# Selective scan: the softplus correction and the running sum of y on TensorE, the store of y on ScalarE, six instead of seven of sixteen du*B products on GpSimd

### What is the reference?

```python
xs = cross_scan(xx)                        # 4 directions k, 256 channels d, 3136 places l
x_dbl = einsum('kcd,bkdl->bkcl', x_proj_w, xs)
dts, Bs, Cs = split(x_dbl, (8, 16, 16))
dts = einsum('kdr,bkrl->bkdl', dt_proj_w, dts)
delta = softplus(dts + dt_bias)
dbu = delta * u                            # u = xs
# 16 states per channel:
h_l = exp(delta_l * A) * h_(l-1) + dbu_l * B_l
y_l = sum over the 16 states of h_l * C_l  # + u * Dskip
y = cross_merge(ys)                        # the four directions are added up
```

### What does the change do?

- The correction and the last sum of softplus move from VectorE to TensorE: `prep` accumulates -(1+e) + 1 + e + total by matmuls with the negated identity, a row of ones and the identity. (1+e) goes to a new SBUF tile `one` instead of `prep`.
- The old y is added into `ps_y` by a matmul through the identity at the first state of a half-phase, and ScalarE copies `ps_y` to `y`, where VectorE added the two.
- `ON_POOL` has six states instead of seven, so VectorE multiplies du*B for ten states and TensorE spreads B for ten.
- The steps are put at other items.

```diff
--- before.py
+++ after.py
@@ -18,7 +18,7 @@
 LINES = HW // NCH
 CH = L // NCH
 HCH = CH // 2
-ON_POOL = (1, 3, 5, 7, 9, 11, 13)
+ON_POOL = (1, 4, 6, 9, 11, 14)
 
 
 SUB = 448
@@ -473,6 +473,9 @@
         stk = sb("stk", [96, 2, CH], BF16)
         decay = sb("decay", [P, CH])
         total = sb("total", [P, CH])
+        one = sb("one", [P, CH])
+        negative = sb("negative", [P, P])
+        ones_row = sb("ones_row", [1, WIDE], BF16)
         cs = sb("cs", [P, NST, CH])
         bs = sb("bs", [P, len(ON_POOL), CH])
         a = sb("a", [P, AR, CH])
@@ -489,7 +492,7 @@
         h_ready, state_saved = sem("h_ready"), sem("state_saved")
         g_ready, g_summed, y_added = sem("g_ready"), sem("g_summed"), sem("y_added")
         raw_ready, abs_ready, exp_ready, log_ready = sem("raw_ready"), sem("abs_ready"), sem("exp_ready"), sem("log_ready")
-        total_ready, one_ready, lost_ready = sem("total_ready"), sem("one_ready"), sem("lost_ready")
+        total_ready, one_ready = sem("total_ready"), sem("one_ready")
         sum_ready, du_ready, delta_ready = sem("sum_ready"), sem("du_ready"), sem("delta_ready")
         xd_ready, xs_ready, hi_ready, mid_ready = sem("xd_ready"), sem("xs_ready"), sem("hi_ready"), sem("mid_ready")
         less_hi, less_mid, stk_ready = sem("less_hi"), sem("less_mid"), sem("stk_ready")
@@ -539,8 +542,8 @@
             return a[:, dve_items(i) % AR, :], slot[:, i % 2, 0:CH]
 
         SPLITS = ((0, WIDE), (WIDE, CH))
-        RAW_AT, ABS_AT, LOG_AT, TOTAL_AT, ONE_AT, LOST_AT, DELTA_AT = 0, 1, 2, 3, 4, 5, 6
-        XD_AT, HI_AT, MID_AT, LOW_AT = 8, 9, 11, 13
+        RAW_AT, ABS_AT, LOG_AT, TOTAL_AT, ONE_AT, SUM_AT, DELTA_AT = 0, 1, 2, 3, 3, 5, 8
+        XD_AT, HI_AT, MID_AT, LOW_AT = 10, 10, 12, 14
 
         with nc.Block() as block:
 
@@ -573,6 +576,21 @@
                                       start=True, stop=True)
                     m.then_inc(raw_ready, 1)
 
+                def softplus_part(t, step):
+                    if step == 0:
+                        pe.wait_ge(total_ready, t + 1)
+                        pe.wait_ge(one_ready, t + 1)
+                    for lo, hi in SPLITS:
+                        if step == 0:
+                            pe.matmul(prep[:, lo:hi], negative[:, :], one[:, lo:hi], start=True, stop=False)
+                            m = pe.matmul(prep[:, lo:hi], ones_row[:, 0:P], ones_row[:, 0:hi - lo], start=False, stop=False)
+                        elif step == 1:
+                            m = pe.matmul(prep[:, lo:hi], w["ident"][:, :], decay[:, lo:hi], start=False, stop=False)
+                        else:
+                            m = pe.matmul(prep[:, lo:hi], w["ident"][:, :], total[:, lo:hi], start=False, stop=True)
+                    if step == 2:
+                        m.then_inc(sum_ready, 1)
+
                 def spread(i):
                     q, half, n = at(i)
                     if half == 0 and n < 2:
@@ -586,17 +604,23 @@
                     n = i % NST
                     pe.wait_ge(g_ready, i + 1)
                     if n == 0:
+                        q, half, _ = at(i)
                         pe.wait_ge(y_added, i // NST + 2)
+                        for j in range(2):
+                            pe.matmul(ps_y[:, j, 0:HCH], w["ident"][:, :], chunk_view(y, half, *chunk(q))[:, 7 * j:7 * j + 7, :],
+                                      start=True, stop=False)
                     for j in range(2):
                         m = pe.matmul(ps_y[:, j, 0:HCH], w["ident"][:, :], g[:, i % GR, j * HCH:(j + 1) * HCH],
-                                      start=(n == 0), stop=(n == NST - 1))
+                                      start=False, stop=(n == NST - 1))
                     m.then_inc(g_summed, 1)
 
-                pe.wait_ge(ones_set, 1)
+                pe.wait_ge(ones_set, 2)
                 project(0)
                 less(0, 0, hi_ready, less_hi)
                 less(1, 0, mid_ready, less_mid)
                 raw_delta(0)
+                for step in range(3):
+                    softplus_part(0, step)
                 spread(0)
                 for i in range(NI + SUM_LAG):
                     if i + 1 < NI and not pooled(i + 1):
@@ -606,6 +630,8 @@
                         t = 2 * q + half + 1
                         if n == RAW_AT and t < 2 * NQ:
                             raw_delta(t)
+                        if SUM_AT <= n < SUM_AT + 3 and t < 2 * NQ:
+                            softplus_part(t, n - SUM_AT)
                         if half == 0 and q + 1 < NQ:
                             if n == XD_AT:
                                 project(q + 1)
@@ -637,19 +663,17 @@
 
                 def softplus_exp(t):
                     act.wait_ge(raw_ready, t + 1)
-                    wait(act, lost_ready, t)
+                    wait(act, sum_ready, t)
                     act.activation(decay[:, :], prep[:, 0:CH], ACT.Abs).then_inc(abs_ready, 1)
                     act.wait_ge(abs_ready, t + 1)
                     act.activation(decay[:, :], decay[:, :], ACT.Exp, scale=-1.0).then_inc(exp_ready, 1)
 
                 def softplus_log(t):
                     act.wait_ge(exp_ready, t + 1)
-                    wait(act, sum_ready, t)
                     act.activation(total[:, :], decay[:, :], ACT.Ln, bias=1.0).then_inc(log_ready, 1)
 
                 def one_more(t):
-                    act.wait_ge(total_ready, t + 1)
-                    act.activation(prep[:, 0:CH], decay[:, :], ACT.Identity, bias=1.0).then_inc(one_ready, 1)
+                    act.activation(one[:, :], decay[:, :], ACT.Identity, bias=1.0).then_inc(one_ready, 1)
 
                 def keep_delta(t):
                     act.wait_ge(du_ready, t + 1)
@@ -672,6 +696,14 @@
                     end = CH - 1 if k < 2 else 0
                     act.wait_ge(h_ready, i + 1)
                     act.copy(state[:, k, half * NST + n:half * NST + n + 1], h[:, i % HR, end:end + 1]).then_inc(state_saved, 1)
+
+                def store_sums(ph):
+                    q, half = divmod(ph, 2)
+                    act.wait_ge(g_summed, NST * (ph + 1))
+                    v = chunk_view(y, half, *chunk(q))
+                    for j in range(2):
+                        m = act.copy(v[:, 7 * j:7 * j + 7, :], lines(ps_y[:, j, 0:HCH]))
+                    m.then_inc(y_added, 1)
 
                 copy_projection(0)
                 copy_mid(0)
@@ -691,6 +723,8 @@
                         continue
                     q, half, n = at(i)
                     t = 2 * q + half + 1
+                    if n == SUM_LAG and i > NST:
+                        store_sums(i // NST - 1)
                     if t < 2 * NQ:
                         if n == ABS_AT:
                             softplus_exp(t)
@@ -707,6 +741,7 @@
                             copy_mid(q + 1)
                         if n == LOW_AT:
                             copy_low(q + 1)
+                store_sums(2 * NQ - 1)
 
             @block.vector
             def _(dve):
@@ -715,31 +750,12 @@
                     dve.scalar_tensor_tensor(out=total[:, :], in0=prep[:, 0:CH], scalar=0.0, in1=total[:, :],
                                              op0=ALU.max, op1=ALU.add).then_inc(total_ready, 1)
 
-                def softplus_lost(t):
-                    dve.wait_ge(one_ready, t + 1)
-                    dve.scalar_tensor_tensor(out=prep[:, 0:CH], in0=prep[:, 0:CH], scalar=-1.0, in1=decay[:, :],
-                                             op0=ALU.add, op1=ALU.subtract).then_inc(lost_ready, 1)
-
-                def softplus_sum(t):
-                    dve.wait_ge(lost_ready, t + 1)
-                    dve.tensor_tensor(prep[:, 0:CH], total[:, :], prep[:, 0:CH], ALU.subtract).then_inc(sum_ready, 1)
-
                 def weigh_input(t):
                     q, half = divmod(t, 2)
                     dve.wait_ge(sum_ready, t + 1)
                     wait(dve, pool_dbu_ready, pool_items(NST * (t - 1)) if t >= 2 else 0)
                     dve.tensor_tensor(lines(du[:, half, :]), lines(prep[:, 0:CH]), chunk_view(u, half, *chunk(q)),
                                       ALU.mult).then_inc(du_ready, 1)
-
-                def add_sums(ph):
-                    q, half = divmod(ph, 2)
-                    dve.wait_ge(g_summed, NST * (ph + 1))
-                    dve.wait_ge(y_added, ph + 2)
-                    v = chunk_view(y, half, *chunk(q))
-                    for j in range(2):
-                        yy = v[:, 7 * j:7 * j + 7, :]
-                        m = dve.tensor_tensor(yy, yy, lines(ps_y[:, j, 0:HCH]), ALU.add)
-                    m.then_inc(y_added, 1)
 
                 def scale_input(i):
                     q, half, n = at(i)
@@ -770,28 +786,22 @@
 
                 for half in range(2):
                     dve.tensor_scalar(y[:, half, :], u[:, half, :], w["Dsum"][:, half:half + 1], None, ALU.mult).then_inc(y_added, 1)
```

(10 more changed lines are left out.)

### What does the profiler show before the change?

How to read it: one execution, slowest core, us unless ns; L and a number is a source line. 1 busy time by engine, 2 the same in 40 slices (tenths; PEclk the granted TensorE clock), 3 DMA queues, 4 the chain that set the end, 5 groups by cost and what they waited for, 6 DMA issues and landing times. The chain is left out here.

```text
span 12289.5 us, 120623 instructions
## 1 busy us (share of the span) xinstructions
PE 9698.2 (79%) x33920; PEld 5681.5 (46%) x33920; DVE 8778.9 (71%) x9319; ACT 5071.7 (41%) x9072; POOL 6332.2 (52%) x3944
## 2 busy tenths in 40 slices
PE   6777667777677776777759999898989799777777
PEld 2333333333333333333329999555555558334343
DVE  7999979999699996999961111272727281878878
ACT  4555445554355553555520000555646460312312
POOL 6999849999499994999940000000000000523523
PEclk8999989999799997999979999898989795676576
DMA  3333224333233331333310000000000003000000
GB/s 102 99 115 103 86 73 121 95 119 92 72 97 120 93 122 47 113 101 116 98 70 0 0 0 20 7 5 8 5 8 5 8 0 118 11 13 5 9 13 5
DMA packets 248697, 705.24 MB, mean 57 GB/s; under 512 B 28498, under 2 KB 36762, under 8 KB 243939
## 3 DMA queue, kind: packets, MB, share of 16 engines
q1 hardware_dynamic: 248258, 700.34, 18.3%
HBM read 664.91 MB, written 35.32 MB: 57 GB/s over the span
## 5 line engine op out<-in xcount | busy, mean ns | idle before, releaser
L812 POOL TENSOR_TENSOR sc_g<-sc_h,sc_cs 128x784 f32<-128x784 f32 x2048 | 3754.3, 1853 | 242.7 <-DVE sc_h L768 209.9
L591 PE MATMUL sc_ps_y<-sc_g,ident 128*128 128x392 f32 x8192 | 3291.6, 540 | 111.9 <-DVE y L741 98.7
L591 PEld LDWEIGHTS sc_ps_y<-sc_g,ident 128*128 128x128 f32 x8192 | 1582.8, 207 | 1328.5 <-issue 425.6
L768 DVE TENSOR_TENSOR_SCAN sc_h<-sc_a,sc_state,sc_slot 128x784 f32<-128x784 f32 x1152 | 2127.6, 1847 | 49.7 <-ACT sc_a L663 8.8
L805 POOL TENSOR_TENSOR sc_dbu<-sc_du,sc_bs 128x784 f32<-128x784 f32 x896 | 1666.8, 1860 | 92.8 <-DVE sc_du L731 92.8
L768 DVE TENSOR_TENSOR_SCAN sc_h<-sc_slot,sc_state,sc_dbu 128x784 f32<-128x784 f32 x896 | 1641.7, 1832 | 33.4 <-POOL sc_dbu L805 29.5
L582 PE MATMUL sc_slot<-sc_stk,w_sel 96*128 96x512 bf16 (+1 forms) x2304 | 612.1, 349 | 1257.5 <-DVE sc_h L768 1257.3
L663 ACT ACTIVATE sc_slot<-sc_delta,w_A 128x784 f32<-128x784 f32 x896 | 822.6, 918 | 1221.7 <-DVE sc_h L768 1219.8
L428 PE MATMUL sp_sums<-maps,w_scnn 128*128 x7920 | 1211.7, 323 | 8.5 <-DVE sp_mark L435 8.5
L428 PEld LDWEIGHTS sp_sums<-maps,w_scnn 128*128 128x128 f32 x7920 | 1210.7, 200 | 9.3 <-issue 9.3
L749 DVE TENSOR_TENSOR sc_slot<-sc_du,sc_slot 128x784 f32<-128x784 f32 x1152 | 1107.6, 961 | 124.4 <-PE sc_slot L582 124.2
(11 more groups left out here) (304 smaller groups left out, 13525.1 us busy)
## 6 DMA issues: line engine op xcount, KB each, us to landing
sc_cs<-scan_rows SPq DMA_DIRECT2D x1024, 392.0 KB, 3.9
sc_bs<-scan_rows SPq DMA_DIRECT2D x448, 392.0 KB, 4.8
ex_up<-in_w SPq DMA_DIRECT2D x16, 1024.0 KB, 4.9
ex_down<-in_w SPq DMA_DIRECT2D x16, 1024.0 KB, 5.2
xb<-in_x SPq DMA_DIRECT2D x8, 1568.0 KB, 6.6
scan_rows<-sc_xs SPq DMA_DIRECT2D x64, 98.0 KB, 1.8
x_after_layer<-so_res SPq DMA_DIRECT2D x28, 224.0 KB, 1.9
xr<-x_after_layer SPq DMA_DIRECT2D x1, 6272.0 KB, 23.4
```

The costliest lines, as they stand in the source:

```text
L591: m = pe.matmul(ps_y[:, j, 0:HCH], w["ident"][:, :], g[:, i % GR, j * HCH:(j + 1) * HCH], start=(n == 0), stop=(n == NST - 1))
L768: dve.tensor_tensor_scan(h[:, i % HR, order], decays[:, order], inputs[:, order], state[:, k, s:s + 1], ALU.mult, ALU.add).then_inc(h_read ...
L812: pool.tensor_tensor(g[:, i % GR, :], h[:, i % HR, :], cs[:, n, :], ALU.mult).then_inc(g_ready, 1)
```

### How long did it take before?

| | |
|---|---|
| time, median of 3 | 12295.36 us (12280.52 to 12306.38) |
| profiled execution | 12291.2 us, its span 12289.5 us |
| VectorE (DVE) busy | 8778.9 us, 71% of the span |
| TensorE (PE) busy | 9698.2 us, 79% |
| GpSimd (POOL) busy | 6332.2 us, 52% |
| ScalarE (ACT) busy | 5071.7 us, 41% |
| h*C products on GpSimd (L812) | 2048, 3754.3 us |
| sums into ps_y on TensorE (L591) | 8192 matmul instructions, 3291.6 us |

### What did the forecast say?

VectorE and GpSimd bound the scan before, with TensorE joining them near 40 us after. TensorE's 40.3 us plus 2.1 us of waits gave 42.4 us per half-phase, 1.0 less, times 128: about 130 us gained, 12165 us, range 12050 to 12340.

### What happened to the run time?

Slower: a run takes 2.6% more time than it did.

The changed kernel takes 12609.78 us (12605.61 to 12624.78) against 12299.67 us (12280.52 to 12306.38) of the kernel before, a ratio of 1.0257 with a 95% interval of 1.0239 to 1.0275: slower by 310 us. The profiled execution has a span of 12622.9 us.

A forecast was written before the change was run, and what follows sets the result against it.

The forecast's parts named there:

- VectorE and GpSimd would both be relieved: In the scan, per half-phase: VectorE falls from 41.9 to 39.6 us busy, GpSimd from 41.6 to 39.7 us.
- relieving one alone gives nothing: In the scan, VectorE and GpSimd, both 96% busy, bind together, so relieving only one would gain nothing.
- TensorE's new work: In the scan: four sum-sized passes and two bf16 passes add 7.4 us per half-phase, making 40.3 us of TensorE.
- The three softplus passes: On TensorE in each half-phase: three added passes, each sized like one state's sum into ps_y, 1.6 us.
- The pass for the old y: On TensorE in each half-phase: one added pass, sized like one state's sum into ps_y, 1.6 us.
- only gains two small copies: ScalarE in the scan, busy 24.0 us per half-phase, was said to gain just two small copies; no time given.
- The waits: Per half-phase of the scan: waiting adds about 2.1 us to the fullest engine, where it added 1.5 before.
- The way to a slower kernel that was named: In the scan: softplus passes between spreads delay TensorE, half-phase 44.5 us, about 12435 us; slower overall had chance 0.19.

### Why was the prediction wrong?

The forecast was a gain of 130 us, to 12165 us; measured was a loss of 310 us, 12609.78 us. The main cause is where ScalarE's store of the finished sum stands in ScalarE's list. TensorE finishes a half-phase's sum, and may not start the next one until the store is done and the old y can be read; the store stood behind a Ln (softplus's logarithm), a table load of 1.28 us and two exponentials, and TensorE sat idle 4.8 us per half-phase, where it had waited 0.8 us for VectorE's add before. The next spread of B, that for state 5, came late by that, and VectorE waited for it 4.0 us per half-phase. With the store moved one item ahead and nothing else changed, TensorE's wait fell to 1.6 us and the kernel took 12136 us, 474 us less.

Point by point:

- That VectorE and GpSimd would both be relieved held. Their busy time per half-phase fell from 41.9 and 41.6 to 40.0 and 40.0 us; the forecast was 39.6 and 39.7. That relieving one alone gives nothing, no run shows.
- TensorE's new work was forecast at 7.4 us per half-phase, 40.3 in all; 38.3 was measured. The three softplus passes came to 122.4 us over 26.2 half-phases, 4.7 us, as forecast. The pass for the old y was sized at 1.6 us and measured 75.9/26.2 = 2.9. So VectorE and GpSimd stayed the fullest engines, not TensorE, as the forecast had it.
- That ScalarE "only gains two small copies" is the step that failed: no wait of TensorE for these copies was counted. In size it is right: 32.1/26.2 = 1.2 us of an engine that is busy just over half the time. But the copies stand between two sums of TensorE, and what they cost is set by how long they wait for their turn. The question had been how busy ScalarE is; it should have been what stands ahead of the copies in its list at the moment when the sum is done. The trace of the kernel before shows that (start, duration): a 1.28 us table load on each side of the Ln, then exponentials, around the moment when VectorE added y.

```profile
735.99 1.28 ACT L648 ACT_TABLE_LOAD   x1
...
738.25 1.28 ACT L663 ACT_TABLE_LOAD   x1
...
736.74 1.01 DVE L741 TENSOR_TENSOR y<-y,sc_ps_y 128x392 f32<-128x392 f32 x2
```

- The waits were put at 2.1 us per half-phase, on top of the fullest engine. Above the fullest one, VectorE, they were 45.8 - 40.0 = 5.8 us. With the store one item earlier they were 42.0 - 39.9 = 2.1 us, and the time was 12136 us beside the 12165 forecast. How close that comes is in part luck: the 2.1 us were an allowance that was read from no row, and they were added to 40.3 us of TensorE, which was then busy 1077.38/28.6 = 37.7.
- The way to a slower kernel that was named, softplus passes that delay the spreads, was priced at 12435 us. TensorE did fall behind, but not there: the wait among the softplus passes is 0.6 us per half-phase. With the softplus back on VectorE, and the store still late, the kernel took 12792.5 us, with the long wait unchanged; with y added on VectorE again and the softplus left on TensorE it took 12170 us.

The account closes: VectorE's work fell by 1.9 us per half-phase and its waits for spreads rose by 4.3 (1.0 to 5.3), a loss of 2.4 us; times 128 half-phases that is 307 us, and 310 were measured. The figures come from a stretch of the first image, taken for the whole scan.

The pass for the old y is a smaller part of the same delay. Without that pass, and with the store still late, the kernel took 12509 us, 101 us less, and TensorE still waited 4.8 us for the store.

TensorE was also slow when it went on: in the 4.4 us behind one such idle stretch the granted clock was 0.61 on the mean (1.00 is 2.4 GHz), and a state's sum took 2.57 us, where it takes 1.48 at the full clock. An estimate from such rows: at the full clock the pass for y (1.55 us with the store moved) and that sum would have taken 3.0 us in place of 4.4, so some 1.4 of the 3.3 us that VectorE waited there came with the slow clock. No run parts the clock from the idle stretch ahead of it.

Two sentences of the Trainium skill bear on it. Its page "PSUM — Partial Sum Buffer", section "Engine vs sequencer instructions", says that ScalarE's, VectorE's and GpSimd's queues are strictly first in, first out; this trace agrees, since one such store began at 730.82 us, behind everything listed ahead of it, though its sum was done at 727.22. Its page "ScalarE: Activation LUTs", section "What ACT_TABLE_LOAD costs", puts a table load at about 1283 ns; here 26 loads ahead of the exponentials took 33.4 us, 1283 ns each.

### What carries over to other kernels?

Work that is moved to an engine with idle time costs what stands ahead of it in that engine's list at the moment when it is needed, not its own length; look up that moment in the timeline of the receiving engine before counting the move as free. This matters above all for a step that closes a loop, like emptying a single PSUM buffer that the next sum needs, and for an engine that also switches tables. When a change makes busy engines idle without adding work, ask first which handoff came late, and move that one before undoing the rest.

### What did the hardware show that was not expected?

TensorE's time for a pass depended on how its moving operand, the one that it streams through (here y), lies in SBUF. The pass that adds the old y has the same size for all four directions, but the directions that read the image by columns (56 elements apart) took twice as long at the full clock. From the timeline of the kernel with the store moved, two such passes of TensorE (start, duration), first one by rows, then one by columns:

```profile
684.87 1.56 PE L610 MATMUL sc_ps_y<-y,ident 128*128 128x392 f32 x4 [1.42 <-ACT y L705]
...
769.10 3.10 PE L610 MATMUL sc_ps_y<-y,ident 128*128 128x392 f32 x4 [2.15 <-ACT y L705]
```

And the windows view of the second, for its clock (columns as in the windows above):

```profile
769.10:772.20 3.10, 3.10 (x5) 1.07 (x6) 3.10 (x3) 3.09 (x5) 3.10 (x2) 1.00 0.58 212
```

1.56 us against 3.10 us for the same four instructions, both at a granted clock of 1.00. The projection shows the same in the changed kernel, 2.83 us at 795.46 and 5.94 us at 702.90, both at clock 1.00. So with the store moved the pass for y costs 1.55 us in half of the half-phases and 3.10 in the others, where the forecast had 1.6 for all. The pass by columns hardly follows the clock: in the changed kernel, behind an idle stretch, it took 3.20 us at 822.34, with a granted clock of 0.50, while passes by rows, also behind idle stretches, took 1.85 to 2.95 us. Both the layout and the clock thus stand behind the 2.9 us on the mean there.
